# Gathering the adapter matrices A in two halves, with W's second part between them and W's fifth part ahead of Eg

## The edit

Each gather of A now brings one half of the 16 chunks (columns of `a_raw`). The first halves go out from the same three queues as before; the row numbers for them are read from `ids_sb` without a range check. W's parts 1 to 3 are issued once the first gather has landed, as before. GpSimd waits for the same gather, reads all eight numbers with the check, and issues all eight second halves. ScalarE packs part 1 as soon as the first halves are there, issues the constants, and then waits for the second halves to pack part 3; VectorE waits for them ahead of part 2. SyncE issues W's part 4 ahead of Eg and no longer behind it. The warm-up is four matmuls and a half one, where it was seven.

```diff
-WARM_UP = 7
+WARM_UP = 4
+FIRST_HALF, SECOND_HALF = slice(0, CH // 2), slice(CH // 2, CH)
...
+        def load_first_ids(eng, batches):
+
+            _, values = nc.values_load_multi_w_load_instructions(
+                ids_sb[0:1, batches[0]:batches[-1] + 1], engines=[eng.engine], min_val=0, max_val=A.shape[0] - 1,
+                skip_runtime_bounds_check_because="every number is read and checked again for the gather of A's second half")
+            return zip(batches, values)
+
-        def gather_a(eng, b, index, loaded):
+        def gather_a(eng, b, index, columns, loaded):
             p = place(b)
-            eng.dma_start(a_raw[:, p:p + 1, :, :], A[bass.ds(index, 1)].rearrange("a p c r -> p a c r")).then_inc(loaded, 16)
+            eng.dma_start(a_raw[:, p:p + 1, columns, :], A[bass.ds(index, 1), :, columns].rearrange("a p c r -> p a c r")).then_inc(loaded, 16)
...
@@ sync
-            for b, index in load_ids(sp, SP_GATHERS):
-                gather_a(sp, b, index, a_first if b == SP_GATHERS[0] else a_loaded)
+            for b, index in load_first_ids(sp, SP_GATHERS):
+                gather_a(sp, b, index, FIRST_HALF, a_first if b == SP_GATHERS[0] else a_loaded)
...
+            load_w(1, 0)
             sp.dma_start(eg_sb, EgT).then_inc(eg_loaded, 16)
-            load_w(1, 0)
             load_w(1, 1)
...
@@ gpsimd
-            for b, index in load_ids(pool, POOL_GATHERS):
-                gather_a(pool, b, index, a_pooled)
+            for b, index in load_first_ids(pool, POOL_GATHERS):
+                gather_a(pool, b, index, FIRST_HALF, a_pooled)
+
+            pool.wait_ge(a_first, 16)
+            for b, index in load_ids(pool, range(BATCH)):
+                gather_a(pool, b, index, SECOND_HALF, a_later)
...
@@ scalar
-            for b, index in load_ids(act, ACT_GATHERS):
-                gather_a(act, b, index, a_loaded)
+            for b, index in load_first_ids(act, ACT_GATHERS):
+                gather_a(act, b, index, FIRST_HALF, a_loaded)
...
-            for s in (1, 3):
+            def pack(s):
                 pack_a(s * QC, (s + 1) * QC, lambda o, i: act.activation(o, i, ACT.Copy)).then_inc(a_act, 1)
 
+            pack(1)
             act.dma_start(spread_sb, spread).then_inc(consts_loaded, 16)
...
             act.dma_start(bias_sb[:, :], bias).then_inc(consts_loaded, 16)
+            act.wait_ge(a_later, 16 * BATCH)
+            pack(3)
...
@@ vector
             pack_a(1, QC, dve.tensor_copy).then_inc(a_dve, 1)
+            dve.wait_ge(a_later, 16 * BATCH)
             pack_a(2 * QC, 3 * QC, dve.tensor_copy).then_inc(a_dve, 1)
...
@@ tensor
             for n in range(WARM_UP):
                 pe.matmul(out_ps[0][:, :], warm[:, 0:P], warm, start=True, stop=True)
+            pe.matmul(out_ps[0][:, half(0)], warm[:, 0:P], warm[:, half(0)], start=True, stop=True)
```

More of the change, by code:

```diff
@@ L178, in adaln_ffn_kernel @@
         a_pooled = sem("a_pooled")
+        a_later = sem("a_later")
         be_loaded = sem("be_loaded")
```

## The program it belongs to

```python
# x: (8, 512, 2048) f32, ids: (8,) in 4..50, A: (64, 2048, 16), B: (64, 16, 2048), all f32
Bx = jnp.einsum('bni,bri->bnr', x, B[ids])
c = jnp.einsum('bnr,bor->bno', Bx, A[ids])                  # the condition, (8, 512, 2048)
base = jnp.einsum('bnd,od->bno', c, W_base) + b_base        # W_base: (2048, 2048)
logits = jnp.einsum('bnd,ed->bne', c, W_gate)               # 8 experts
# top 2 of softmax(logits), normalised to route_w
h = jnp.einsum('bnd,erd->bner', c, A_ffn)                   # rank 16
delta = jnp.einsum('bner,eor->bno', h * route_w[..., None], B_ffn)
return x + base + delta
```

## The kernel as it stood

| what | before |
|---|---|
| time, median of 3 (lowest to highest) | 242.38 us (242.12 to 242.90) |
| the profiled execution: time, span | 242.01 us, 240.4 us |
| PE busy | 234.5 us (98%) |
| DVE, ACT, POOL busy | 126.8, 35.1, 22.2 us |
| DMA, mean over the span | 368 GB/s |
| granted TensorE clock | 1.00 in every slice |
| the chain that ended last | PE 93%, DMA 4%, DVE 1% |

### Its profile

One profiled execution on the slowest core, in us unless ns is written; L12 is line 12 of the kernel. 1 busy time (PEld: TensorE's weight loads), 2 busy tenths in 40 slices (PEclk: granted clock), 3 DMA queues, 4 the chain that ended last, 5 costly groups with the idle time before them and its releaser, 6 DMA issues.

```text
span 240.4 us, 2954 instructions
## 1 busy us (share of the span) xinstructions
PE 234.5 (98%) x1139; PEld 100.9 (42%) x1139; DVE 126.8 (53%) x260; ACT 35.1 (15%) x68; POOL 22.2 (9%) x48
## 2 busy tenths in 40 slices
PE   7999999999999999999999999999999999999993
PEld 3443663433543443444343534343344354354441
DVE  0100060200646373394783990986198489569984
ACT  0300001313200400102300103400430000010000
POOL 2000020010011000100020020012001201101000
PEclk9999999999999999999999999999999999999999
DMA  5999999999999999999999999988989985824996
GB/s 202 380 417 421 412 422 416 425 414 421 420 419 424 424 417 420 425 413 307 349 368 427 423 427 426 412 367 282 358 321 357 330 367 241 359 102 184 397 380 262
DMA packets 15680, 88.57 MB, mean 368 GB/s; under 512 B 2162, under 2 KB 4594, under 8 KB 5682
## 3 DMA queue, kind: packets, MB, share of 16 engines
q1 hardware_dynamic: 10082, 58.00, 60.8%
q0 software_dynamic: 4128, 29.62, 30.0%
q10 hardware_dynamic: 1456, 0.75, 1.0%
HBM read 54.82 MB, written 33.55 MB: 368 GB/s over the span
## 4 chain that ended last, share of the span: by engine, by line
PE 93%; DMA 4%; DVE 1%; DVEq 0%; issue 0%
PE out_ps L683 31%; PE g_ps L623 19%; PE g_ps L683 16%; PE bx_ps L652 12%; DMA m_sb<-WT 4%; PE out_ps L609 3%; PE out_ps L638 3%; PE tok_ps L660 3%; PE out_ps L633 2%; PE tok_ps L698 2%; PE bx_ps L666 1%; PE g_ps L638 0%; DVE x_sb L572 0%; PE g_ps L633 0%; DVE z_sb L471 0%; PE tok_ps L706 0%
## 5 line engine op out<-in xcount | busy, mean ns | idle before, releaser
L683 PE MATMUL out_ps<-zt_sb,m_sb 128*128 128x512 f32 x168 | 77.7, 597 | 0.0
L572 DVE SCALAR_TENSOR_TENSOR x_sb<-out_ps,bias_sb,x_sb 128x512 f32<-128x512 f32 x74 | 53.5, 748 | 15.0 <-PE out_ps L683 11.0
L623 PE MATMUL g_ps<-m_sb,a_sb 128*128 128x512 f32 x128 | 57.6, 597 | 0.2
L683 PEld LDWEIGHTS out_ps<-zt_sb,m_sb 128*128 128x128 f32 x168 | 31.0, 190 | 39.1 <-issue 35.5
L683 PE MATMUL g_ps<-zt_sb,m_sb 128*128 128x512 f32 x86 | 41.9, 599 | 0.0
L623 PEld LDWEIGHTS g_ps<-m_sb,a_sb 128*128 128x128 f32 x128 | 23.4, 190 | 29.3 <-issue 26.9
L572 DVE SCALAR_TENSOR_TENSOR x_sb<-g_ps,bias_sb,x_sb 128x512 f32<-128x512 f32 x37 | 27.3, 748 | 13.7 <-PE g_ps L683 12.0
L652 PE MATMUL bx_ps<-x_sb,b_sb 128*32 128x512 f32 x224 | 26.0, 595 | 0.0
L683 PEld LDWEIGHTS g_ps<-zt_sb,m_sb 128*128 128x128 f32 x86 | 15.7, 190 | 19.3 <-issue 17.6
L368 POOL DMA_DIRECT2D out<-x_sb x24 | 12.8, 532 | 102.1 <-DVE x_sb L572 102.1
L411 ACT ACTIVATE m_sb<-out_ps 128x512 f32<-128x512 f32 x28 | 14.5, 603 | 20.0 <-PE out_ps L638 20.0
(11 more groups left out here) (79 smaller groups left out, 102.8 us busy)
## 6 DMA issues: line engine op xcount, KB each, us to landing
x_sb<-xT SPq DMA_DIRECT2D x28, 1024.0 KB, 13.6
out<-x_sb POOLq DMA_DIRECT2D x24, 1024.0 KB, 9.1
m_sb<-WT SPq DMA_DIRECT2D x16, 1024.0 KB, 12.5
out<-x_sb SPq DMA_DIRECT2D x7, 512.0 KB, 2.9
m_sb<-xT SPq DMA_DIRECT2D x3, 1024.0 KB, 15.6
out<-m_sb POOLq DMA_DIRECT2D x3, 1024.0 KB, 8.9
m_sb<-EgT SPq DMA_DIRECT2D x1, 1088.0 KB, 13.5
be_sb<-BeT SPq DMA_DIRECT2D x1, 1024.0 KB, 11.7
```

The lines of the kernel that those rows point to most:

```text
L572: dve.scalar_tensor_tensor(out=x, in0=out_bank[OUT_BANK[n]][:, :], scalar=bias_sb[:, c:c + 1], in1=x, op0=ALU.add, op1=ALU.add).then_inc(o ...
L623: mm = pe.matmul(g_ps[q % 2][:, :], a_sb[:, c, :, :].rearrange("p b r -> p (b r)"), w_ring[:, s, i, :], start=(c == 0), stop=(c == CH - 1))
L683: pe.matmul(out_bank[OUT_BANK[n]][:, :], m_sb[:, b // STRIPS, c // QC, b % STRIPS, (c % QC) * P:(c % QC + 1) * P], zt_sb[:, b % Z_SLOTS, : ...
```

## Forecast, written ahead of the run

PE was taken as the bound. A gross gain of 1.5 to 2 us, partly taken back by GpSimd's gathers and the late constants, left 0.4 us off, from 242.4 to 242.0 us, range 240.8 to 244.0.

## On the chip

Run time went up by 2.5%.

The changed kernel takes 248.50 us (248.36 to 249.36), beside 242.58 us (242.12 to 242.90) for the kernel before in the same comparison: ratio 1.0253, 95% interval 1.0223 to 1.0283. The forecast was 242.0 us. The profiled execution has a span of 246.8 us, where it had 240.4 us.

The account below looks back on a forecast made before the run.

Parts of the forecast that it names:

- What bounds the kernel: Whole kernel: PE hardly stops once it takes up W at 9.74 us, so only its first 35 us can change.
- The earlier start: First matmul on W: half of A saves 1.3 us of transfer, warm-up 2.1 us, so it starts near 8.0 us.
- The start of the second gathers: GpSimd's gathers of A's second halves: begun near 7.8 us.
- The issue: GpSimd's eight gathers: 4.9 us to issue, from 1.22 us for two, ending near 12.7 us.
- The landing: A's second halves: land 3 us after issue; with 0.4 us of pack, W's third part can start near 16.5 us.
- The way to a slower kernel: Gathers in turn with W's large packets land near 19 us, W's third part 2.5 us late: 244.5 us; slower 0.23.
- The constants as a cap on the gain: Before PE's transpose at 34.80 us: constants still land at 30 us, so PE gains at most some 0.6 us.
- W's fifth part ahead of Eg: PE's wait for W's fifth part, 0.65 us: with Eg behind it, that part comes some 2.5 us earlier.

## Review

### Why the forecast was wrong

The main cause: the last of GpSimd's eight gathers of A's second halves landed at 21.25 us, while PE had used up the first halves at about 15.7 us. They were late mostly because SyncE's queue kept every DMA engine busy with W and Eg. The first packet of the gathers went 3.8 us after the first issue, and from there on they took turns, one packet for one of W's or Eg's, mostly of 8 KB. With all that SyncE issues behind W's second part held back until A had landed, the same gathers landed at 16.16 us, the last 2.05 us after its issue where it had been 7.50 us. PE stood for 6.1 us, and 1.9 us came on top because its clock fell to half in that wait.

**The ledger.** Before, W's second part began at 13.46 us, so its third at about 16.9 (eight instructions of 0.429 us); after, the third began at 21.85: 4.95 us later, about the wait of 6.11 less the 1.10 of the earlier start. The 24 instructions from there to Eg took 10.92 us before (16.9 to 27.82) and 12.40 after: 1.48 us more. Together 6.43 us, the shift of the transpose (34.80 to 41.23) and of the span (6.4). The 1.48 us are 1.86 of half clock less 0.38 that PE no longer waits for W's fifth part: with PE kept at work in the wait the same 24 took 10.54 us.

**What bounds the kernel: right.** The forecast said that PE is the bound and that only its first 35 us can change. The shift made by 41 us and that of the whole span are the same, 6.4 us.

**The earlier start: right in kind, short by 0.6 us.** The forecast had the first matmul on W at 8.0 us; it came at 8.64, 1.10 us earlier than before. Most of the difference lies in the forecast's own sum: 1.3 us of transfer saved puts the pack at 8.1 us (9.37 less 1.3) and, with the 0.37 us from the pack's start to the matmul (9.37 to 9.74), the matmul at 8.4 and not 8.0.

**The start of the second gathers: mis-sized by 1.8 us.** The forecast had GpSimd begin near 7.8 us; it issued the first gather at 9.60. The first gather's landing at 6.47 us released it, and reading and checking eight numbers took until about 9.1 us, which the sum had not priced from any row. With the numbers read ahead of that wait the gathers were issued 2.14 us earlier, landed 1.3 us earlier, and the kernel took 246.83 us in place of 248.50.

**The issue: right.** Eight gathers in 4.9 us were forecast from two in 1.22; they took 4.69.

**The landing: the step that failed.** The forecast let the last gather land 3 us after the end of its issue, at 15.7 us. It landed 6.96 us after it (14.29 to 21.25), 4.0 us more. With the late start and the quicker issue (1.8 more, 0.2 less) that is the 5.55 us between 15.7 and 21.25. The forecast gave no row for the 3 us. The nearest is that of GpSimd's two gathers in the kernel before, 3.8 us from issue to landing at the median, and these met little of W: from 6 to 8 us q1 moved 302 packets of only 0.27 MB, mostly short rows of A. The second halves met q1 full of W and Eg: from 13 to 21.2 us the engines moved 346 packets of q1 (2.47 MB) and 256 of q0 (0.52 MB), and from 16 to 20 us, with all three queues at work, 151 of q1, 151 of q0 and 148 of q10. The trace of before already showed such turns: from 14 to 20 us it has 318 packets of q1 and 319 of q10,

```profile
q1 hardware_dynamic: 318, 2.40, 95.1%
q10 hardware_dynamic: 319, 0.12, 7.3%
```

and the constants on q10, 0.2 MB issued from 9.41 us on, were not all there before 29.96 us. The forecast used these late constants as a cap on the gain and did not carry their cause over to the new gathers. The Trainium skill, "DMA: Bandwidth & Descriptors", section "Queues, rings and completion order", says that each DMA engine goes round the queues that have work and changes over after a packet; the packet counts agree. Turns alone do not explain why a gather's first packet stood for 3.8 us. That standing was 1.4 us where SyncE's queue ran dry, so the same traffic has most of it, but how is not shown.

After the landing the forecast's sum has another slip: 15.7 us and 0.4 us for the pack are 16.1 us, and it wrote 16.5 for the third part's start. The slip set the start 0.4 us later than the terms give, and has no part in the miss.

**The clock: left out.** Neither the sum nor the way in which it was to end slower priced it. PE stood still from 15.7 us; by 18.9 us the granted clock had fallen from 1.00 to 0.50 (from 2.4 to 1.2 GHz), and it stayed there for some seven microseconds, nearly four of them with PE at work again. This is the granted clock of after in three stretches (PE busy, PEld, DVE, ACT, POOL, clock, DMA share, GB/s):

```profile
13.00:18.90 5.90, 2.74 (x7) 0.95 (x5) 0.00 (x0) 0.00 (x0) 1.17 (x3) 0.99 1.01 363
18.90:25.60 6.70, 3.75 (x5) 1.71 (x6) 0.43 (x1) 0.63 (x1) 0.00 (x0) 0.50 1.02 417
25.60:34.00 8.40, 8.40 (x20) 3.70 (x20) 2.73 (x7) 1.19 (x2) 1.62 (x7) 1.00 0.97 355
```

Filling the wait with 5.3 us of matmuls on zeros brought the kernel from 248.5 to 246.7 us, with A as late as in the changed kernel. The Trainium skill, "TensorE: Matmul & The Clock Gate", section "Part 1: The HAM clock gate", has the array's clock follow how busy PE has lately been; the two traces, with and without the filling, agree (mean granted clock 0.999 and 0.986).

**The way to a slower kernel: named, but too cheap.** As the strongest way to lose, the forecast had the gathers in turn with W's packets, landing near 19 us, and 244.5 us. The mechanism is the measured one, and the landing came at 21.25 us; this way was priced without the late numbers and without the clock. Its 2.5 us of delay beside the 242.4 us of the kernel before would in any case have made 244.9.

**The constants as a cap on the gain: arrival right, cap not tested.** They landed at 30.02 us (forecast: 30), but PE now came to their use 6.4 us late, so whether they would have kept a gain down to 0.6 us is not shown.

**W's fifth part ahead of Eg: the stop gone, the gain not to be seen.** Issued ahead of Eg with nothing else changed, it made the kernel 242.36 us beside 242.39 (ratio 0.9982 to 1.0029), though PE's stop at the fifth part, some 0.4 us, was gone from the trace.

Does a better queue save the split? With the second halves on SyncE's queue ahead of W's third part they landed at 15.41 us and the kernel took 244.75 us: some 3.2 of the 5.9 us of loss are gone, but W's third part, behind the eight issues of 0.52 us and the eight gathers themselves, lands at 18.06 us, PE waits 2.15 us for it, and the clock falls again. That run also issued the gathers some 2 us earlier, so its gain is not the queue's alone. Whether any order of the split beats gathering A whole was not tried further.

### What to carry to other kernels

Price the landing of a small transfer by what the other queues hold at that moment. Count its packets per DMA engine, and give each the time of one packet of every other busy queue beside its own: here 16 packets per engine took 7.4 us, about 0.46 us a turn, of which some 0.33 us were a packet of W. To that comes the time before its first packet moves at all, here 3.8 to 4.1 us behind a full queue of W and 1.4 us where that queue ran dry. An issue-to-landing time read in another stretch of the same trace isn't that price; look for a transfer that already shares the engines with the same traffic, as the constants did here. And where a new wait can stop TensorE for some microseconds, add the half clock behind it to the price: 1.9 us here, behind a wait of 6.1.

### What the runs showed of the hardware that was not expected

- The turns cut both ways. With A's second halves on SyncE's queue the constants had landed by 15.23 us and not at 30 us. The DMA queues of that kernel, 12 to 14 us:

```profile
DMA packets 1511, 0.59 MB, mean 296 GB/s; under 512 B 467, under 2 KB 1507, under 8 KB 1507
...
q1 hardware_dynamic: 758, 0.37, 69.8%
q10 hardware_dynamic: 753, 0.22, 44.6%
```

  One packet of q10 for each of q1 again, but those of q1 are now 512 B rows of A, and in 2 us the constants got more turns (753) than in the 6 us from 14 to 20 of the kernel before (319).
- Starting a queue's work earlier need not end it earlier by as much. A 2.14 us earlier issue moved the first packet only 1.8 us forward (11.6 in place of 13.4), and the 256 packets then took 8.0 us in place of 7.4, so the landing came 1.3 us earlier.
- A newly issued transfer can stand before its first packet moves. In the changed kernel q0 moved nothing from 9 to 13 us, with six of its gathers issued, and the constants, issued from 8.26 us on, moved their first packet at 11.9 us.
- Reading and checking eight numbers cost GpSimd some 2.6 us, more than four of its gathers' issues.
- After a wait of 2.15 us the clock still fell. In the profiled execution of the kernel with the second halves on SyncE's queue PE stood from 15.95 to 18.10 us, and the clock went to 0.50 at 18.7 us, with PE already at work again. The four executions of that kernel took 243.42 to 246.84 us at mean granted clocks of 0.999 down to 0.983, so the loss differs from one to the next. The 1.16 us that PE waited ahead of its first part of W in the changed kernel left the clock at 1.00.
